# A decoder layer on one core: where the turn of the second norm's rows stands in odd attention steps

## The chip, the core and the metric

The kernel runs on one core of a Trainium2 chip. The core has five engines with a queue of instructions each: PE (TensorE, matrix products into PSUM banks; its weight loads are shown apart as PEld), DVE (VectorE), ACT (ScalarE), POOL (GpSimd) and SP, which issues transfers. An engine takes its queue strictly in the written order. An instruction that waits for a semaphore holds everything that is behind it on its own engine. The metric is device microseconds of one execution. Before the change the median of three runs is 983.84 us (981.8 to 984.11).

## The reference, cut to what matters

The input is 32 sequences of 128 tokens with 256 channels. Three blocks follow each other, each with a residual and a layer norm:

```
x = layernorm(x + retention(x))            # 16 heads of 16, decay mask, group norm
x = layernorm(x + attention(x, ctx))       # causal softmax, 16 heads
x = layernorm(x + experts(x))              # 8 experts, the best 2 of each token
```

The retention multiplies the scores q k by a decay per head and normalises its whole output by one mean and variance of the sequence. The attention takes its queries from the first norm's rows and its keys and values from ctx. The experts' router needs the second norm's rows, turned so that channels lie on the partitions: `logits = x2 @ router.T`. Each token's two best experts and its place in their lists follow from the logits, and the place of a sequence's tokens depends on how many tokens of the sequences before went to each expert.

## The kernel before, in words

The attention part works through 32 steps, one new sequence per step, with four sequences in flight: step k does the retention of sequence k, the query-major scores of sequence k-1, the softmax and values of k-2, and the second norm and router of k-3 (the list places of k-4). The expert part follows with 37 slots of 256 rows. It is not touched.

The order on each engine is written out by hand in a function `step(k)` per engine, with a branch for even and one for odd k. Semaphores carry the dependences; there is no scheduler. On PE an odd step runs, in this order: ret_scores(k), att_back(k-3), the projection of the next keys (prep_k, in pairs of sequences), x1_turn(k-1), att_proj(k-3), qx(k-1), att_scores(k-2), ret_values(k), rank(k-4), the projection of the next queries (prep_q), gn_mean(k), y_back(k), max_scores(k-1), x2_turn(k-3), att_values(k-2), logits(k-3), prep_v(k+1), o_turn(k-2), max_turn(k-1). What the names in this stretch stand for:

- gn_mean (L605): two sums of the retention output become mean and mean square, for DVE's gn_moments (L1285).
- y_back (L611): two turns (transposes, 128 x 128) of the retention output y_raw into bank_g.
- max_scores (L647, L651): the query-major scores, 32 products on 32 rows of the array each, and 16 products that add the causal mask. They serve only to find each query's largest score: DVE reduces them (att_max, L1269, four reductions), copies the maxima (max_twice, L1275), and PE turns these in max_turn (L664).
- x2_turn (L722): two turns of the second norm's rows into bank ps_f. It waits for x2_done (DVE's L1343 has written the rows) and, but for the first sequence, for rank_read of the sequence before, since the same bank holds the two rank tables (L736, L737) until DVE has read them in put (L1367, L1368). ACT copies the turned rows out (L1060), and logits (L728) uses them.
- att_values (L690): weights times values. o_turn (L700) turns its output; att_norm on DVE (L1324) divides it.

On DVE an odd step runs ret_decay (L1264), ln2_stats (k-3), ln2_norm (L1343), x_low (L1256), gn_moments(k) (L1285), put(k-4) (L1367 to L1372), gn_centre (L1292), four att_max(k-1) (L1269), lg_out (L1348), ln1_stats, max_twice (L1275), ln1_sum, att_norm(k-2), ln1_norm (L1315, the first norm's rows x1), max_split, pick. In an even step put stands ahead of ln2_norm and gn_moments. In an even step PE runs max_scores ahead of gn_mean, so that there x2_turn stands right behind y_back already.

On POOL a step holds the power for the second norm (L1703), the masks of the weights (L1667), the powers of the group norm and of the first norm, and the sends of rows to the experts' lists. From step 20 to 27 it also splits a piece of the first expert's weights at the end of each step (L1761).

Of the kernel before, what the change touches and what calls it, by code (L numbers as in the profile page):

```python
# [63 lines left out]
def decoder_kernel(nc, x, turned, kv_blocks, w_qkv, gn_scale, gn_shift, wq_t, wk_t, wv_t, wo_t, bo,  # L64
# [7 lines left out]
    with ctx:  # L72
# [242 lines left out]
        def pair_run(stage, m, *more):  # L315
            if 0 <= m < B // 2:
                stage(m, *more)

        def run(stage, c, *more):
            if c.exists():  # L320
                stage(c, *more)
# [179 lines left out]
        def _(pe):  # L501
# [242 lines left out]
            def step(k):  # L744
                odd = k % 2
                if not odd:
                    run(ret_scores, At(k))
                    run(att_back, At(k - 3))
                    run(x1_turn, At(k - 1))
                    pair_run(prep_kx, k // 2)  # L750
                    run(qx, At(k - 1))
                    run(att_proj, At(k - 3))
                    run(att_scores, At(k - 2))
                    run(ret_values, At(k))
                    run(rank, At(k - 4))
                    run(max_scores, At(k - 1))
                    run(gn_mean, At(k))
                    run(y_back, At(k))
                    run(x2_turn, At(k - 3))
                    run(att_values, At(k - 2))  # L760
                    run(logits, At(k - 3))
                    run(prep_v, At(k + 1))
                    run(o_turn, At(k - 2))
                    run(max_turn, At(k - 1))
                if odd:
                    run(ret_scores, At(k))
                    run(att_back, At(k - 3))
                    pair_run(prep_k, (k + 1) // 2)
                    if k == B - 1:
                        pe.wait_ge(s["v_out"], B)  # L770
                        pe.sem_inc(s["rows_turned"], EVER)
                        turn_rows(0)
                    run(x1_turn, At(k - 1))
                    run(att_proj, At(k - 3))
                    run(qx, At(k - 1))
                    run(att_scores, At(k - 2))
                    run(ret_values, At(k))
                    run(rank, At(k - 4))
                    pair_run(prep_q, (k + 1) // 2)
                    if k == B - 1:  # L780
                        fc0(0)
                    run(gn_mean, At(k))
                    run(y_back, At(k))
                    run(max_scores, At(k - 1))
                    run(x2_turn, At(k - 3))
                    run(att_values, At(k - 2))
                    run(logits, At(k - 3))
                    run(prep_v, At(k + 1))
                    if k == B - 1:
                        fc0(1)  # L790
                    if k < B - 1:
                        run(o_turn, At(k - 2))
                        run(max_turn, At(k - 1))
# [7 lines left out]
            def turn_rows(g):  # L801
                pe.wait_ge(s_rows, 16 * (g + 1))
                for k in range(NCH):
                    for half in range(HALVES):
                        last = tr(ps_xs(g)[:, k * SLOT + half * P:k * SLOT + (half + 1) * P],
                                  rows[:, half, k * P:(k + 1) * P], ident)
                last.then_inc(s["rows_turned"], 1)
# [52 lines left out]
            def fc0(j):  # L860
                if j == 0:
                    pe.wait_ge(s["w_ready"], HC)
                    pe.wait_ge(s["xs_ready"], 1)
                fc(0, j, w_hi[0], w_lo[0])
# [24 lines left out]
            def drain():  # L889
# [38 lines left out]
                proj0(7)  # L928

            steps(step, between)  # L930
            drain()
            slot(1, 0, rank_out)
# [967 lines left out]
```

## Time and profile before

| | |
|---|---|
| median of three runs | 983.84 us |
| profiled execution, its own time | 983.55 us |
| its span (first to last instruction) | 981.6 us |
| mean granted TensorE clock | 0.974 of full speed |
| PE busy | 920.4 us, 94% of the span |
| DVE busy | 687.0 us, 70% |
| ACT busy | 607.2 us, 62% |
| POOL busy | 463.8 us, 47% |
| chain that ended last: PE's share | 70% |
| attention, steps 3 to 30 | 55.8 to 474.0 us of the span |

The profile shows one execution. A timeline row gives the start, the time until the last of the merged instructions ended, the engine, the line of the kernel, the operation, what it writes and reads, and the shapes; brackets at the end give the idle time of that engine just before, and what ended it. Matrix products are pipelined: their rows overlap, so that the distance between two starts says what PE's queue spends on a piece, not the shown duration. A turn of 128 x 128 shows as a matrix product with the identity, which lies in the tile small.

### The profile page before, as it was taken

The numbers are of one execution on the slowest core, as the hardware profiler recorded it, in microseconds if no ns is written. First come the engines' busy times: TensorE is split into PE (matmuls) and PEld (weight loads), VectorE is DVE, ScalarE is ACT, GpSimd is POOL, SyncE is SP. The second block draws the span as 40 slices with busy tenths as digits, with TensorE's granted clock in tenths as the row PEclk, the third lists the DMA queues.
The fourth block names the chain that finished last, engine by engine and source line by source line (L and its number), as shares of the span: only waits on it lengthen the run. The fifth ranks groups of instructions, "written<-read, shape, count | busy, mean of one in ns | idle before, by whom it ended". The sixth has DMA issues, their size and how long they took to land.

```text
span 981.6 us, 28963 instructions
## 1 busy us (share of the span) xinstructions
PE 920.4 (94%) x10333; PEld 813.8 (83%) x10333; DVE 687.0 (70%) x1977; ACT 607.2 (62%) x1531; POOL 463.8 (47%) x767
## 2 busy tenths in 40 slices
PE   6899999999999999999988999999999999999950
PEld 4788888888888888888777999999999999999950
DVE  3577888888888888988754677575755775665536
ACT  3556657656656666566565577576765675665536
POOL 0246667677667777676745422222222322222223
PEclk7999999999999999999999999999999999999985
DMA  8111141112111111113012452523435433523228
GB/s 281 45 39 56 56 148 43 59 56 67 56 56 41 60 56 56 56 41 124 24 39 51 119 139 44 140 46 70 116 54 134 99 85 56 132 44 48 43 39 336
DMA packets 57359, 79.85 MB, mean 81 GB/s; under 512 B 5728, under 2 KB 46048, under 8 KB 57120
## 3 DMA queue, kind: packets, MB, share of 16 engines
q1 hardware_dynamic: 41504, 58.50, 18.5%
q0 software_dynamic: 13536, 18.16, 10.8%
q10 hardware_dynamic: 2208, 1.73, 0.6%
q8 instruction: 67, 1.10, 0.5%
q14 instruction: 44, 0.36, 0.1%
HBM read 52.10 MB, written 29.71 MB: 83 GB/s over the span
## 4 chain that ended last, share of the span: by engine, by line
PE 70%; DVE 11%; ACT 7%; issue 6%; POOL 3%; DMA 2%; ACTq 0%; DVEq 0%; SPq 0%; POOLq 0%
PE bank L824 16%; PE bank L838 11%; PE bank L511 9%; PE bank L840 5%; PE bank L673 3%; PE bank L647 3%; PE bank L573 3%; PE bank L714 2%; PE bank L626 2%; PE bank L690 2%; PE bank L598 2%; DVE row_max L1269 2%; ACT h_f L1167 2%; PE bank L593 1%; ACT last_out L1239 1%
## 5 line engine op out<-in xcount | busy, mean ns | idle before, releaser
L1727 POOL DMA_INDIRECT residual_sum<-y_w,meta_i x72 | 115.6, 1606 | 298.8 <-DVE y_w L1539 271.9
L824 PE MATMUL bank<-xs_hi,w_both 128*128 128x256 f32 x1152 | 242.0, 287 | 0.7 <-ACT h_f L1167 0.4
L1161 ACT ACTIVATE h_parts<-bank,bfc_s 128x256 fp32r<-128x256 f32 x288 | 140.1, 486 | 152.8 <-PE bank L824 150.1
L1497 DVE TENSOR_TENSOR h_parts<-h_f,h_parts 128x256 fp32r<-128x256 f32 x288 | 121.3, 425 | 139.4 <-ACT h_f L1167 136.8
L838 PE MATMUL bank<-w_both,h_parts 128*128 128x512 f32 x544 | 200.0, 398 | 1.1 <-DVE h_parts L1497 1.1
L824 PEld LDWEIGHTS bank<-xs_hi,w_both 128*128 128x128 f32 x1152 | 191.3, 190 | 8.7 <-issue 1.5
L824 PE MATMUL bank<-xs_lo,w_both 128*128 128x256 f32 x576 | 162.7, 283 | 0.0
L840 PE MATMUL bank<-w_both,h_parts 128*128 128x256 f32 x544 | 153.0, 281 | 0.0
L1167 ACT ACTIVATE h_f<-bank,bfc_s 128x256 f32<-128x256 f32 x288 | 139.4, 484 | 3.9 <-DVE h_parts L1497 3.4
L838 PEld LDWEIGHTS bank<-w_both,h_parts 128*128 128x128 f32 x544 | 102.5, 188 | 19.9 <-DVE h_parts L1497 3.7
L824 PEld LDWEIGHTS bank<-xs_lo,w_both 128*128 128x128 f32 x576 | 109.6, 190 | 0.0
L840 PEld LDWEIGHTS bank<-w_both,h_parts 128*128 128x128 f32 x544 | 102.7, 189 | 0.0
L1667 POOL TENSOR_SCALAR_AFFINE_SELECT att_p<-att_p 128x512 f32<-128x512 f32 x128 | 82.2, 671 | 6.4 <-ACT att_p L1047 6.3
L1269 DVE TENSOR_REDUCE row_max<-bank 128x4 f32<-128x512 f32 x128 | 79.4, 681 | 4.8 <-PE bank L651 4.8
L1264 DVE TENSOR_TENSOR ret_p<-bank,decay 128x512 f32<-128x512 f32 x128 | 79.3, 683 | 3.7 <-PE bank L573 3.7
L1717 POOL DMA_INDIRECT sent_rows<-x_row,pos x64 | 64.2, 1003 | 20.1 <-issue 14.7
L1047 ACT ACTIVATE att_p<-bank 128x512 f32<-128x512 f32 x128 | 66.1, 603 | 10.8 <-PE bank L678 10.8
L673 PE MATMUL bank<-qx_own,kxT 32*128 32x256 f32 x512 | 44.8, 401 | 0.0
L647 PE MATMUL bank<-kxT,qx_own 32*128 32x128 f32 x1024 | 44.7, 287 | 0.0
L511 PE MATMUL bank<-h_parts,wqk_hi 128*128 128x256 f32 x128 | 39.8, 311 | 4.5 <-DVE xc_lo L1256 3.8
L1011 ACT ACTIVATE v_ret<-bank 128x256 f32<-128x256 f32 x32 | 12.3, 384 | 47.6 <-PE bank L511 47.6
L1703 POOL TENSOR_TENSOR l2rstd<-l2var,small 128x1 f32<-128x1 f32 x32 | 18.1, 565 | 49.1 <-DVE l2var L1335 48.4
(185 smaller groups left out, 2197.3 us busy)
## 6 DMA issues: line engine op xcount, KB each, us to landing
rows<-sent_rows SPq DMA_DIRECT2D x37, 258.0 KB, 2.7
xc_raw<-in_turned SPq DMA_DIRECT2D x32, 256.0 KB, 2.8
w_raw<-in_w_fc SPq DMA_DIRECT2D x8, 1024.0 KB, 5.1
w_raw<-in_w_proj SPq DMA_DIRECT2D x8, 1024.0 KB, 7.6
x_t<-in_x SPq DMA_DIRECT2D x32, 128.0 KB, 2.2
residual_sum<-x_row SPq DMA_DIRECT2D x32, 128.0 KB, 1.7
last_in<-residual_sum SPq DMA_DIRECT2D x7, 512.0 KB, 7.1
result<-last_out SPq DMA_DIRECT2D x7, 512.0 KB, 3.0
```

The source lines that it names most:

```text
L511: last = mm(to, left, right, start=(n == 0), stop=(n == len(passes) - 1))
L673: mm(ps_s[r][:, at], kxT[c.n // 2 % 2][tile(r), k, c.n % 2 * T:(c.n % 2 + 1) * T], qx_own[c.r % 2][tile(r), k, :, :].rearrange("p j t -> p ...
L824: last = mm(ps_h(g, j), w[:, at:at + P], v[:, k, :], start=(n == 0), stop=(n == 3 * NCH - 1))
L838: mm(ps_sum[half][:, :], h_hi[j % 4][:, cols], w[:, :, at:at + C], start=(j == 0), stop=False)
L840: last = mm(to, h_lo[j % 4][:, cols], w[:, 0, at:at + C], start=False, stop=(j == HC - 1))
L1161: A(h_hi[j % 4][:, :], ps_h(g, j), ACT.Gelu_apprx_tanh, bias=bias)
L1167: A(h_f[j % 2][:, :], ps_h(g, j), ACT.Gelu_apprx_tanh, bias=bias)\
L1264: V.tensor_tensor(ret_p[:, r, :], ps_s[r][:, :], decay[:, r, :], ALU.mult)\
L1269: V.reduce_max(row_max[:, r, 0:HPT], ps_s[r][:, :].rearrange("p (h s) -> p h s", s=T), AX.X)\
L1497: V.tensor_tensor(h_lo[j % 4][:, :], h_f[j % 2][:, :], h_hi[j % 4][:, :].bitcast(f32), ALU.subtract).then_inc(s["h_split"], 1)
L1667: G.affine_select(out=att_p[:, r, :], in_=att_p[:, r, :], pattern=[[0, HPT], [1, T]], base=0, channel_multiplier=-1, compare_op=ALU.is_ge, ...
L1727: G.indirect_dma_start(total, bass.IndirectOffsetOnAxis(meta_i[:, half:half + 1], 0), y_w[:, half, :], None, compute_op=ALU.add)\
```

## The change

In the odd branch of PE's step, `x2_turn(k - 3)` is moved from behind `max_scores(k - 1)` to ahead of it, right behind `y_back(k)`. Nothing else is changed, and the instructions on DVE, ACT, POOL and SP stand in the same order as before. The diff:

```diff
@@ -781,8 +781,8 @@
                         fc0(0)
                     run(gn_mean, At(k))
                     run(y_back, At(k))
+                    run(x2_turn, At(k - 3))
                     run(max_scores, At(k - 1))
-                    run(x2_turn, At(k - 3))
                     run(att_values, At(k - 2))
                     run(logits, At(k - 3))
                     run(prep_v, At(k + 1))
```

The instructions on PE from gn_mean to logits in odd step 5, the first odd one in which x2_turn has both of its waits, before the change; the names of semaphores waited for stand in brackets:

```order
360 L605 MATMUL bank<-y_sums,small 128x2 [waits y_sums]
361 L611 MATMUL bank<-small,y_raw 128x128 [waits qx_out]
362 L611 MATMUL bank<-small,y_raw 128x128
363 L647 MATMUL bank<-kxT,qx_own 128x128 [waits att_exp,qx_out]
366 L651 MATMUL bank<-bits 128x4x32 x16
367 L722 MATMUL bank<-small,x_row_0 128x128 [waits rank_read,x2_done]
368 L722 MATMUL bank<-small,x_row_0 128x128
369 L690 MATMUL bank<-att_p,v_att 32x128 [waits gn_moments,att_masked]
371 L728 MATMUL bank<-rt_s,x2T 128x8 [waits x2_T_out]
```

The same instructions after the change:

```order
360 L605 MATMUL bank<-y_sums,small 128x2 [waits y_sums]
361 L611 MATMUL bank<-small,y_raw 128x128 [waits qx_out]
362 L611 MATMUL bank<-small,y_raw 128x128
363 L722 MATMUL bank<-small,x_row_0 128x128 [waits rank_read,x2_done]
364 L722 MATMUL bank<-small,x_row_0 128x128
365 L647 MATMUL bank<-kxT,qx_own 128x128 [waits att_exp,qx_out]
368 L651 MATMUL bank<-bits 128x4x32 x16
369 L690 MATMUL bank<-att_p,v_att 32x128 [waits gn_moments,att_masked]
371 L728 MATMUL bank<-rt_s,x2T 128x8 [waits x2_T_out]
```

The two turns, with their waits for rank_read and x2_done, now stand between y_back and the 48 products of max_scores. The same move is made in all 15 odd steps from 3 to 31.

On DVE, whose order is the same before and after, this is the stretch of an odd step in which rank_read is raised (by L1368):

```order
228 L1343 TENSOR_SCALAR x_row_0<-x_pre,l2mv,l2rstd 128x256 [waits total_stored2,sent2,ln2_rstd]
229 L1256 TENSOR_TENSOR xc_lo<-xc_raw,h_parts 128x512 [waits xc_high]
230 L1285 COPY gm<-bank 128x2 [waits gn_mean]
231 L1367 TENSOR_TENSOR place<-bank,filled 128x8 [waits ranked]
232 L1368 TENSOR_TENSOR filled<-bank,filled 128x8 [waits put_chain]
233 L1369 TENSOR_TENSOR place<-hot,place 128x16
234 L1372 TENSOR_REDUCE pos<-place 128x2 [waits put_chain]
235 L1292 SCALAR_TENSOR_TENSOR y_c<-bank,gm,gnw 128x256 [waits put_chain,y_back,gn_moments]
236 L1269 TENSOR_REDUCE row_max<-bank 128x4 [waits max_scores] x4
```

Nothing moved here; the copy that waits for gn_mean stands ahead of the instruction that x2_turn waits for, and the reductions that wait for max_scores stand behind it.

## Rows read from the trace of the kernel before

**Rows 1.** Stretches: us, busy us (instructions) of PE, PEld, DVE, ACT, POOL; clock, DMA.

```profile
22.00:490.00 468.00, 459.19 (x7022) 389.71 (x7019) 382.18 (x1081) 294.48 (x790) 314.95 (x634) 1.00 0.18 60
262.24:277.60 15.36, 15.36 (x235) 13.30 (x234) 12.64 (x40) 10.24 (x28) 10.75 (x23) 1.00 0.22 72
413.50:429.62 16.12, 15.76 (x234) 13.33 (x233) 13.43 (x39) 11.30 (x30) 11.89 (x26) 1.00 0.21 67
```

**Rows 2.** Timeline of PE, odd step 17 and into step 18: start, us, instruction.

```profile
271.92 0.42 PE L611 MATMUL bank<-small,y_raw 128*128 128x128 f32 x2
272.27 1.17 PE L647 MATMUL bank<-kxT,qx_own 32*128 32x128 f32 x32
273.27 0.40 PE L651 MATMUL bank<-bits 32*128 32x128 bf16 x16
273.60 0.44 PE L722 MATMUL bank<-small,x_row 128*128 128x128 f32 x2
273.97 1.08 PE L690 MATMUL bank<-att_p,v_att 128*32 128x128 f32 x32
...
277.39 0.27 PE L664 MATMUL bank<-small,row_max 128*128 128x128 f32 x1
...
278.95 0.38 PE L617 MATMUL bank<-small,x 128*128 128x128 f32 x2
...
282.44 0.71 PE L673 MATMUL bank<-qx_own,kxT 32*128 32x256 f32 x7
```

**Rows 3.** Timeline of DVE, odd step 17 and into step 18.

```profile
272.37 0.17 DVE L1368 TENSOR_TENSOR filled<-bank,filled 128x8 f32<-128x8 f32 x1
...
273.68 2.48 DVE L1269 TENSOR_REDUCE row_max<-bank 128x4 f32<-128x512 f32 x4 [0.17 <-PE bank L651]
...
277.01 0.16 DVE L1275 COPY row_max<-row_max 128x16 f32<-128x16 f32 x1
...
278.35 0.41 DVE L1315 TENSOR_SCALAR x<-x_pre,l1mv,l1rstd 128x256 f32<-128x256 f32 x1
...
280.06 2.48 DVE L1264 TENSOR_TENSOR ret_p<-bank,decay 128x512 f32<-128x512 f32 x4
```

**Rows 4.** Timeline of PE, odd step 27.

```profile
423.53 1.17 PE L647 MATMUL bank<-kxT,qx_own 32*128 32x128 f32 x32
...
425.08 0.41 PE L722 MATMUL bank<-small,x_row 128*128 128x128 f32 x2 [0.15 <-DVE filled L1368]
...
429.36 0.33 PE L664 MATMUL bank<-small,row_max 128*128 128x128 f32 x1 [0.21 <-DVE row_max L1275]
```

**Rows 5.** Timeline of DVE, odd step 27.

```profile
421.65 1.90 DVE L1343 TENSOR_SCALAR x_row<-x_pre,l2mv,l2rstd 128x256 f32<-128x256 f32 x1 [1.67 <-POOL l2rstd L1703]
...
424.76 0.17 DVE L1368 TENSOR_TENSOR filled<-bank,filled 128x8 f32<-128x8 f32 x1
...
425.83 2.48 DVE L1269 TENSOR_REDUCE row_max<-bank 128x4 f32<-128x512 f32 x4
...
429.15 0.16 DVE L1275 COPY row_max<-row_max 128x16 f32<-128x16 f32 x1
```

**Rows 6.** Chain that ended last: start, us, what; odd step 17, even step 18.

```profile
273.67 0.37 PE bank L722 x2
...
287.92 0.22 PE bank L722 x2
```

**Rows 7.** Waits of PE, 55 to 480 us: us in total, times, longest.

```profile
PE bank L722 <- DVE filled L1368: 0.7, 4, 0.2
```

**Rows 8.** Two stretches around a fall of the clock, as rows 1; a wait.

```profile
489.60:493.04 3.44, 1.60 (x12) 1.28 (x12) 2.17 (x8) 1.87 (x6) 1.96 (x2) 1.00 0.22 77
493.04:496.45 3.41, 3.41 (x16) 2.58 (x17) 1.20 (x9) 2.53 (x6) 0.00 (x0) 0.50 0.00 0
...
42.69 0.33 PE L664 MATMUL bank<-small,row_max 128*128 128x128 f32 x1 [1.67 <-DVE row_max L1275]
```

**Rows 9.** Timeline of DVE, odd step 3.

```profile
65.79 0.16 DVE L1285 COPY gm<-bank 128x2 f32<-128x2 f32 x1 [0.81 <-PE bank L605]
```

## The prediction

> **What bounds the kernel now.** I read the page first, then each engine's timeline over one odd and one even attention step, then the waits of PE and the chain that ended last. The reader is to see by windows that PE is busy for 459.19 of the 468 us of the steady attention part, that odd step 17 lasts 15.36 us with PE busy throughout, and odd step 27 lasts 16.12 us with PE busy 15.76 [rows 1]. So in attention PE's own queue is the clock of the work, and everything that makes PE stand in its queue is paid unless a later wait had already cost the same time. The change moves two transposes per odd step inside that queue and nothing on any other engine, so the question is which waits they bring with them and what is queued behind them.
>
> **What the moved step waits for.** x2_turn(k-3) waits for x2_done(k-3) and, from step 5 on, for rank_read(k-4), which is raised by the second instruction of put(k-4) on DVE (L1368). In an odd step DVE runs that put after gn_moments(k), and gn_moments waits for gn_mean(k) on PE, two instructions before the place to which x2_turn moves. So the wait cannot be over when PE comes there: DVE must still copy the moments and run two small operations of put. Today the query-major scores (32 matmuls L647 and 16 L651) fill that time. After the change they stand behind the wait.
>
> **A common odd step (17).** PE issues the two turns of y_raw at 271.92, the scores at 272.27, x2_turn at 273.60, att_values at 273.97, max_turn (L664) at 277.39 [rows 2]. On DVE L1368 ends at 272.37 + 0.17 = 272.54, and in step 27, where PE does wait for it, L722 starts 425.08 - (424.76 + 0.17) = 0.15 us behind its end [rows 3 to 5]. After the change x2_turn therefore starts at 272.54 + 0.15 = 272.69 and PE stands 0.42 us from 272.27. A pair of turns ahead of the scores takes 272.27 - 271.92 = 0.35, so the scores start at 273.04, which is 0.77 later than now.
>
> Two things wait behind them. PE's own queue: att_values comes 1.33 after the scores' start (x2_turn does today), at 274.37, or 0.40 later, and the same 0.40 reaches max_turn. DVE: att_max(k-1) (L1269) starts today at 273.68, after an idle 0.17 that ended with the scores, so it moves by the whole 0.77, and so does all that is behind it: L1275 from its end at 277.17 to 277.94, x1 (L1315) from its end at 278.76 to 279.53, ret_decay (L1264) likewise [rows 3]. PE's max_turn waits for L1275; in step 27 it starts 0.05 behind it (429.15 + 0.16 to 429.36) [rows 4, 5]. So max_turn starts at 277.99 in place of 277.39: 0.60 late. Then x1_turn (L617) needs x1: step 17's L617 at 278.95 stands 0.19 behind x1's end, so it absorbs a little and ends 0.6 to 0.7 late; a few us on, the scores of att_scores need the last ret_decay, which ends 0.77 late and today ends (280.06 + 2.48 = 282.54) about when PE gets there (L673 from 282.44) [rows 2, 3]. The step costs between 0.40 (PE alone, if DVE's delay were all slack) and 0.77 (DVE's whole delay); I take 0.70, near the upper end, because three of DVE's results are met in a row with 0.2 us of slack or less.
>
> **The late odd steps (21, 23, 25, 27).** In four odd steps PE already waits for L1368 [rows 7]. There the second norm's rows are held up (L1343 after 1.67 us for the POOL power, a single instruction of 1.90 us beside POOL's masks), and L1368 ends at 424.93 [rows 5]. x2_turn cannot start earlier than today's 425.08, while the scores start today at 423.53 [rows 4]. After the change PE stands from 423.53 to 425.08, 1.55 us, and the scores start at 425.43: 1.90 late. They take 1.40 to their end (272.27 to 273.27 + 0.40 in step 17 [rows 2]), and DVE starts right at that end there (273.68), so att_max starts at about 426.83 in place of 425.83 [rows 5]: 1.00 late. max_turn already waits for DVE in this step (0.21 idle [rows 4]), so no slack is left there and the step costs 1.00. By PE's queue alone: att_values at 425.43 + 1.33 = 426.76, 1.34 late, of which the 0.21 that PE stands at max_turn today is given back: 1.13, the upper end.
>
> **The two other odd steps.** Step 3 turns row 0, which has no rank_read to wait for, and on DVE the copy of the moments (L1285), which is queued behind the rows of x2, starts there after an idle 0.81 us that gn_mean ended [rows 9]: the rows are there before PE comes. The scores only trade places with the turns: 0.35 later for DVE, slack 0.2 at max_turn; 0 to 0.35, taken 0.25. Step 31 has no max_turn behind it, so PE's own 0.40 is the upper end and 0 the lower; taken 0.2.
>
> **Nothing else is priced.** The step issues no DMA, and the copy of x2T on ACT comes earlier, which nobody waits for: logits stand behind att_values, whose second of PE work hides it, and lg_out on DVE stands behind att_max. Since x1 on DVE, the send on POOL and PE all shift alike, POOL's late masks in steps 22 to 28 give nothing back.
>
> **Sum.** Of 15 odd steps 13 have the wait, four of them late: 9 x 0.70 + 4 x 1.00 + 0.25 + 0.2 = 10.75 us. The profiled execution took 983.55 us (span 981.6, 1.95 around it), 0.29 below the shown median of 983.84. 983.55 + 10.75 = 994.3 us. Bounds of this case: 9 x 0.40 + 4 x 1.00 = 7.6, so 991.2; 9 x 0.77 + 4 x 1.13 + 0.35 + 0.40 = 12.2, so 995.8. Own range: 990.5 to 996.
>
> **Rivals.**
> (a) The wait costs nothing and the neighbourhood gains. In the chain the turn of x2 takes 0.37 behind the scores (odd step 17) and 0.22 behind the turns of y_raw (even step 18) [rows 6]. If rank_read were there in time, 15 x 0.15 = 2.2 us would be won: 981.3 us, faster. It needs L1368 0.27 us earlier in a common step and 1.40 in a late one, and no instruction ahead of it is removed. 3%. The Trainium skill (TensorEngine Tiling (Array Packing), Key Properties) says that a change of tiling mode drains the TensorE; moving x2_turn saves one such change per odd step, and by that rule alone the sum would be this rival's. The trace agrees with the rule by the 0.37 against 0.22; it is the wait that the rule leaves out.
> (b) PE's queue alone counts: DVE's later att_max is swallowed by slack that I do not see. Then the sum is the lower bound, 7.6 us, and 991.2. Against it: L1275 ends 0.22 before max_turn starts. 10%.
> (c) The delays vanish in later waits altogether: within 0.3% of now, at about 985. Against it: PE has almost no idle time in which to give them back. 6%.
> (d) The clock. From 489.60 to 493.04 PE was busy 1.60 of 3.44 us, and in the next stretch the granted clock is 0.50, that is 1.2 in place of 2.4 GHz [rows 8]. It stayed at 1.00 over a single wait of 1.7 us early in the attention part (at 42.69; 1.00 from 22 to 490) [rows 1, 8]. The late steps would stand 1.55 us. If each were followed by such a stretch of 3.41 us at half, four times 1.7 us are added: 994.3 + 6.8 = 1001.1. 7%. The Trainium skill (TensorE: Matmul & The Clock Gate, Part 1) says that the clock falls after an idle stretch; this trace shows the same at 493.04, and whether 1.55 us is enough no row decides.
>
> **How the numbers follow.** My case has 74%, (a) 3%, (b) 10%, (c) 6%, (d) 7%. About 0.3%, 3 us, is what a measurement of this kernel can tell from no change: 980.9 to 986.8 is same. Slower: 74 + 10 + 7 = 91%; same: 6%; faster: 3%. (a) is at the edge of its band, counted as faster. The range reaches from below (b), 989.5, to 998.5, part of the way to (d), where only some of the late steps would lose the clock.
>
> **What would show it.** Right: PE idle before L722 ended by DVE's L1368 in 13 odd steps, about 0.4 us in nine and 1.5 in four; odd step 17 some 0.6 to 0.7 us longer; L1269 starting about 0.77 later against L611; even steps unchanged; PEclk 1.00 from 22 to 490 us. Wrong: L722 starting right behind L611 without a wait, odd steps of the same length, or even steps that get shorter by what the odd ones lose.

## The result and the profile after

The change makes the kernel slower: 996.92 us median (995.08 to 1000.0, four runs) against 983.98 before, ratio 1.0137, 95% interval 1.012 to 1.0153. Run twice more, on other occasions, it gave 1.0114 (1.0097 to 1.013) and 1.0135 (1.0107 to 1.0162). The forecast was 994.3 us.

The profiled execution of after took 1000.0 us, the longest of its four. Stretches of it as in [rows 1] (us, busy us and instructions of PE, PEld, DVE, ACT, POOL, granted clock, DMA): odd step 17, even step 18, odd step 27, odd step 21.

```profile
268.06:284.02 15.96, 15.59 (x234) 13.31 (x233) 12.50 (x39) 10.38 (x29) 10.74 (x23) 1.00 0.21 69
284.02:298.19 14.17, 14.17 (x222) 11.94 (x221) 12.02 (x35) 8.30 (x24) 9.92 (x20) 1.00 0.13 39
424.69:441.82 17.13, 15.58 (x234) 13.30 (x234) 13.51 (x39) 11.05 (x30) 11.90 (x26) 1.00 0.19 63
328.36:346.88 18.52, 16.93 (x234) 14.43 (x233) 13.85 (x39) 10.76 (x29) 11.73 (x25) 0.91 0.17 59
```

Step 17 took 15.36 us before and takes 15.96; step 27 took 16.12 and takes 17.13 [rows 1]. PE's busy time is lower than the step by about what it now stands. Step 21 lost a further 1.3 us (17.20 and 17.21 in the two later executions), and its granted clock is 0.91: a part of it ran at half. What is called the clock theory below deals with it.

PE in step 17 after the change (timeline, the same instructions as [rows 2]):

```profile
277.72 0.42 PE L611 MATMUL bank<-small,y_raw 128*128 128x128 f32 x2
278.47 0.41 PE L722 MATMUL bank<-small,x_row 128*128 128x128 f32 x2 [0.34 <-DVE filled L1368]
278.81 1.17 PE L647 MATMUL bank<-kxT,qx_own 32*128 32x128 f32 x32
279.81 0.40 PE L651 MATMUL bank<-bits 32*128 32x128 bf16 x16
280.14 1.08 PE L690 MATMUL bank<-att_p,v_att 128*32 128x128 f32 x32
...
283.77 0.33 PE L664 MATMUL bank<-small,row_max 128*128 128x128 f32 x1
...
285.38 0.42 PE L617 MATMUL bank<-small,x 128*128 128x128 f32 x2
```

DVE in the same step (as [rows 3]):

```profile
278.16 0.17 DVE L1368 TENSOR_TENSOR filled<-bank,filled 128x8 f32<-128x8 f32 x1
...
280.23 2.48 DVE L1269 TENSOR_REDUCE row_max<-bank 128x4 f32<-128x512 f32 x4 [0.92 <-PE bank L651]
...
283.55 0.16 DVE L1275 COPY row_max<-row_max 128x16 f32<-128x16 f32 x1
...
284.89 0.41 DVE L1315 TENSOR_SCALAR x<-x_pre,l1mv,l1rstd 128x256 f32<-128x256 f32 x1
```

L722 starts 0.14 us behind the end of L1368 (278.16 + 0.17). From L611 on, the scores start 1.09 later where they started 0.35 later before: 0.74 late. DVE's reductions start where the scores end, and DVE idles 0.92 us for them in place of 0.17. max_turn (L664) starts 0.06 behind the end of L1275, and 6.05 behind L611 in place of 5.47: 0.58 late. PE's own queue explains 0.37 of that (att_values, L690, comes 2.42 behind L611 in place of 2.05), and the wait for DVE's maxima the rest. x1_turn (L617) starts 0.08 behind x1's end (284.89 + 0.41); it is that close, but PE shows no idle time there.

Late step 27, PE and then DVE (as [rows 4, 5]):

```profile
434.36 0.41 PE L611 MATMUL bank<-small,y_raw 128*128 128x128 f32 x2
436.27 0.41 PE L722 MATMUL bank<-small,x_row 128*128 128x128 f32 x2 [1.49 <-DVE filled L1368]
436.61 1.17 PE L647 MATMUL bank<-kxT,qx_own 32*128 32x128 f32 x32
...
441.56 0.33 PE L664 MATMUL bank<-small,row_max 128*128 128x128 f32 x1
```

```profile
435.95 0.17 DVE L1368 TENSOR_TENSOR filled<-bank,filled 128x8 f32<-128x8 f32 x1
...
438.02 2.48 DVE L1269 TENSOR_REDUCE row_max<-bank 128x4 f32<-128x512 f32 x4 [0.92 <-PE bank L651]
...
441.35 0.16 DVE L1275 COPY row_max<-row_max 128x16 f32<-128x16 f32 x1
```

The wait is 1.49 us, and counted from the start of the step everything from the maxima on is 1.00 late (L1269 at 13.33 us in place of 12.33). The waits of PE from 55 to 495 us (total, times, longest) sum it up; [rows 7] had 0.7 us in 4 times:

```profile
PE bank L722 <- DVE filled L1368: 9.1, 13, 1.6
```

### The profile page after: what moved, and what is told of

Same layout as the page of the kernel before. It is cut to its first block, busy times and chain, and to the rows that moved or that the text cites. A ratio compares the mean times of both kernels' runs of the same rounds, so it can differ in the third digit from the quotient of the medians.

```text
span 997.3 us, 28963 instructions
## 1 busy us (share of the span) xinstructions
PE 929.2 (93%) x10333; PEld 820.3 (82%) x10333; DVE 686.2 (69%) x1977; ACT 604.7 (61%) x1531; POOL 464.8 (47%) x767
## 4 chain that ended last, share of the span: by engine, by line
PE 71%; DVE 12%; ACT 7%; issue 6%; POOL 3%; DMA 1%; ACTq 0%; DVEq 0%; SPq 0%; POOLq 0%
PE bank L824 16%; PE bank L838 11%; PE bank L511 9%; PE bank L840 5%; PE bank L647 3%; PE bank L673 3%; PE bank L690 3%; PE bank L573 2%; PE bank L714 2%; DVE row_max L1269 2%; PE bank L626 2%; PE bank L598 2%; ACT h_f L1167 2%; PE bank L593 1%; ACT last_out L1239 1%
## 5 line engine op out<-in xcount | busy, mean ns | idle before, releaser
L1269 DVE TENSOR_REDUCE row_max<-bank 128x4 f32<-128x512 f32 x128 | 79.4, 681 | 15.8 <-PE bank L651 15.8
L1703 POOL TENSOR_TENSOR l1rstd<-l1var,small 128x1 f32<-128x1 f32 x32 | 17.6, 549 | 59.0 <-DVE l1var L1309 58.9
L1051 ACT ACTIVATE att_o<-bank 128x512 f32<-128x512 f32 x32 | 19.1, 597 | 38.2 <-PE bank L690 38.2
```

The lines of the kernel that those rows point to most:

```text
L1269: V.reduce_max(row_max[:, r, 0:HPT], ps_s[r][:, :].rearrange("p (h s) -> p h s", s=T), AX.X)\
```

## The experiments

**The changed kernel again, twice.** No edit.

> The changed kernel once more. Wait theory (PE stands at x2_turn until DVE's second put instruction, and the scores, DVE's maxima and all behind them start late): odd steps 5 to 19 and 29 again 15.98 us and steps 23 to 27 17.13 us, total 995 to 998 us. Clock theory (a good part of the loss is the clock falling at half speed behind the long waits of the late steps): the fall inside step 21 and the long halves behind step 31 come back at the same places in this execution; if they are accidents of the one profiled execution, they move or go away while the step times stay.

> The changed kernel once more, as the reference on the same chip for the run before: 995 to 997 us, steps as before; clock theory: again one stretch at half clock in or right behind one of the steps 21 to 27.

Medians 995.17 and 997.13 us. From the start of step 5 to the start of step 31 the three profiled executions of the changed kernel took 399.83, 399.88 and 399.79 us, before 388.60: 11.2 us more each time. The common odd steps are 15.97 to 16.00 us and three late ones 17.13 to 17.21 in all three. One late step is longer, but not the same one: step 21 in the first, step 27 in the two others (18.47 and 18.45). The falls of the clock from step 31 on and one in step 2, ahead of any moved instruction, come and go: the first execution had a stretch of 3.4 us at half clock at 44.1 us, the other two had none there. So of the first execution's 15.7 us over before, about 1.4 (step 2) and 2.9 (from step 31 on) are accidents of that execution; from step 31 on the two others took 506.67 and 507.74 us, before 507.58.

**rank_read earlier, with the changed order (e2) and the old one (e3).** In DVE's odd step, in both, `put` goes ahead of `x_low` and `gn_moments`:

```diff
                     run(ln2_norm, At(k - 3))
+                    run(put, At(k - 4))
                     if k >= 0:
                         pair_run(x_low, (k + 2) // 2, 1)
                     run(gn_moments, At(k))
-                    run(put, At(k - 4))
```

> The changed order on PE, and on DVE in odd steps put(k-4) moved from behind gn_moments to ahead of the split of the next input, so that rank_read is raised about 1.5 us earlier. Wait theory: in the common odd steps no PE idle before x2_turn, step 15.35 to 15.5 us; in the late ones rank_read at about 10.4 us of the step, a wait of 0.4 in place of 1.5, step 16.1 to 16.4; total 984 to 987 us. Position theory (the loss comes from the scores standing behind the two turns, and from DVE's maxima behind those, whatever is waited for): the odd steps stay 0.4 us or more above before, total 990 us or more.

> The order of before on PE with the same move of put on DVE, to tell what that move does by itself. Wait theory: 983 to 985 us, the four waits of 0.15 us before x2_turn in the late steps gone and nothing else changed; x2_turn behind the scores never waits. If the move of put itself won or lost 2 us or more, the run before this one would have to be read against this one, not against the kernel before.

Measured: 984.21 us with the changed order (ratio 1.0001, 0.9981 to 1.0022) and 984.28 with the old one (1.0001, 0.999 to 1.0012). In the medians the move of put is worth nothing by itself, and with it no cost of the change is left, with PE's order left as changed. So the wait is what costs, and the position theory (990 us or more) falls. The medians tell this to about 2 us. The steps tell more: from the start of step 5 to the start of step 31, e2 and e3 took

```profile
85.22:475.00 389.78, 386.75 (x5903) 328.93 (x5902) 326.31 (x937) 247.18 (x671) 274.30 (x556) 1.00 0.20 65
86.91:474.61 387.70, 385.72 (x5904) 328.88 (x5903) 326.73 (x937) 248.68 (x671) 273.69 (x555) 1.00 0.20 65
```

Before took 388.60 there. The move of put by itself saves 0.9 us, most of it in the late steps, which no longer wait for rank_read (15.91 to 16.02 us in place of 16.12 to 16.19). Against e3 the changed order still costs 2.1 of its 11.2 us: 0.11 in a common odd step, about 0.07 in the even one behind it, and 0.10 to 0.12 in the late steps, where L722 still waits 0.38 to 0.47 us. Step 17 of e2 on PE and on DVE:

```profile
272.88 0.42 PE L611 MATMUL bank<-small,y_raw 128*128 128x128 f32 x2
273.13 0.38 PE L722 MATMUL bank<-small,x_row 128*128 128x128 f32 x2
273.44 1.17 PE L647 MATMUL bank<-kxT,qx_own 32*128 32x128 f32 x32
274.44 0.40 PE L651 MATMUL bank<-bits 32*128 32x128 bf16 x16
274.77 1.08 PE L690 MATMUL bank<-att_p,v_att 128*32 128x128 f32 x32
...
278.40 0.33 PE L664 MATMUL bank<-small,row_max 128*128 128x128 f32 x1
```

```profile
271.61 0.17 DVE L1368 TENSOR_TENSOR filled<-bank,filled 128x8 f32<-128x8 f32 x1
...
274.86 2.49 DVE L1269 TENSOR_REDUCE row_max<-bank 128x4 f32<-128x512 f32 x4 [0.97 <-PE bank L651]
...
278.18 0.16 DVE L1275 COPY row_max<-row_max 128x16 f32<-128x16 f32 x1
```

L1368 now ends before the turns come, and L722 follows L611 after 0.25 us. From L611 to att_values (L690) PE needs 1.89 us, where it needed 2.05 before [rows 2]: the two turns side by side do save 0.16 us of PE's queue. It is not collected: the scores end 0.21 later, max_turn is 0.05 late by DVE, and the step is 15.47 us, 0.11 over before.

**x2_turn between the products and the masks of the scores (e8).** max_scores takes a function that it calls ahead of its masks:

```diff
-            def max_scores(c):
+            def max_scores(c, between=None):
...
+                if between:
+                    between()
                 for b in range(NT):
...
-                    run(max_scores, At(k - 1))
-                    run(x2_turn, At(k - 3))
+                    run(max_scores, At(k - 1), lambda: run(x2_turn, At(k - 3)))
```

> In all odd steps x2_turn between the 32 products of the scores and their 16 masks. Wait theory: in the common steps rank_read is there by then, no idle before x2_turn; the scores end 0.35 us later, max_turn has 0.2 of slack, so 0.1 to 0.2 us per step; in the late ones PE stands about 0.6 us, the scores end at about 12.4 us of the step, where DVE is ready anyway: 0 to 0.3 us; total 985 to 987 us. Position theory (scores that end behind the two turns cost what the change costs): 992 us or more.

986.19 us (ratio 1.0033, 1.0013 to 1.0053). The total is as expected, and far from the 992 us of the position theory; the common step isn't: 15.73 us, 0.37 over before, where 0.1 to 0.2 was expected. The late steps are 0.02 to 0.04 longer than before. PE and DVE in step 17 (lines below the edit are 2 higher on PE and 1 higher on DVE):

```profile
274.60 0.41 PE L611 MATMUL bank<-small,y_raw 128*128 128x128 f32 x2
274.94 1.17 PE L647 MATMUL bank<-kxT,qx_own 32*128 32x128 f32 x32
276.05 0.44 PE L724 MATMUL bank<-small,x_row 128*128 128x128 f32 x2
276.42 0.40 PE L653 MATMUL bank<-bits 32*128 32x128 bf16 x16
...
280.38 0.33 PE L666 MATMUL bank<-small,row_max 128*128 128x128 f32 x1
```

```profile
276.84 2.48 DVE L1270 TENSOR_REDUCE row_max<-bank 128x4 f32<-128x512 f32 x4 [0.65 <-PE bank L653]
```

PE waits for nothing here, but the scores end 0.47 later, not 0.35: with the turns between them, from the first of the 32 products to the first mask it takes 1.48 us (276.42 - 274.94) where it took 1.00 [rows 2]. PE's own queue is only 0.11 late behind that (att_values 2.15 behind L611 in place of 2.04), so most of the 0.37 is DVE's. With this run there are three doses of one cause, counted in us from L611:

| step 17 | scores end | later than before | max_turn starts | later than before |
|---|---|---|---|---|
| before | 1.75 | | 5.47 | |
| e2 | 1.96 | 0.21 | 5.52 | 0.05 |
| e8 | 2.22 | 0.47 | 5.78 | 0.31 |
| after | 2.49 | 0.74 | 6.05 | 0.58 |

max_turn is late by the delay of the scores less 0.16, in all three. From step 5 to step 31 e8's profiled execution took 3.97 us more than before, while its median is only 2.0 us over before's 984.17 of that occasion; from step 31 on it was 1.7 us shorter (505.9 against 507.6 us), with one fall of the clock there ahead of the end where before had two. Whether this explains the whole difference stays open.

**Late steps alone (e4), all but the late ones (e5).** The place depends on the step:

```diff
+                    first_turn = k in (21, 23, 25, 27)      # e5: k not in (21, 23, 25, 27)
+                    if first_turn:
+                        run(x2_turn, At(k - 3))
                     run(max_scores, At(k - 1))
-                    run(x2_turn, At(k - 3))
+                    if not first_turn:
+                        run(x2_turn, At(k - 3))
```

> x2_turn ahead of the scores in steps 21, 23, 25 and 27 only, elsewhere as before. Wait theory: 1.00 us for each of the four, 988 us, other odd steps 15.36. Clock theory: besides these 4 us another 1.3 us for each fall of the clock behind a wait of 1.5 us, up to 993 us, with the granted clock at half in or behind these steps.

> x2_turn ahead of the scores in all odd steps but 21, 23, 25 and 27. Wait theory: the costs add up; nine steps of 0.63 and their even neighbours 0.05 each, 0.1 for step 3, little for step 31: about 6.3 us, 990 us, with x2_turn waiting about 0.33 us in each of the nine and at its old place in the four late ones. Clock theory: no wait longer than 0.5 us is left, so no fall of the clock between steps 5 and 30; if falls in this part go on, they do not hang on the long waits.

e4: 988.58 us, 1.0051 (1.0035 to 1.0068); its late steps are 17.22, 17.13, 17.14, 17.14 us, its other odd steps 15.35, and its one profiled execution has no fall of the clock between steps 5 and 30. e5: 990.36 us, 1.0055 (1.0038 to 1.0072); nine steps of 15.99 to 16.01 us, late ones 16.13 to 16.21, no fall either. By medians over before the parts are 4.6 and 6.2 us, together 10.8; the whole change cost 11.2 to 13.6, so that 0.4 to 2.8 us are left over. By the steps from 5 to 30 the parts are 4.06 and 6.26 us, together 10.3; the whole is 11.2, of which 1.1 is a fall of the clock (1.3 in its late step, less 0.25 in the even one behind it). So in these steps of the profiled executions the costs add up to within 0.2 us; what is left over in the medians was not placed.

**max_twice earlier, with the changed order (e6) and the old one (e7).** In DVE's odd step, in both:

```diff
+                        run(max_twice, At(k - 1))
                         run(lg_out, At(k - 3))
                     run(ln1_stats, At(k))
                     if k < B - 1:
-                        run(max_twice, At(k - 1))
                         run(ln1_sum, At(k))
```

> The changed order on PE, and on DVE in odd steps the copy of the maxima (max_twice, for which max_turn waits) ahead of lg_out and the first norm's statistics, about 1 us earlier. Chain theory (all of DVE is late, and what follows max_turn, x1 and the decayed scores, is met without slack too): max_turn only 0.37 late in place of 0.58, but x1_turn waits for DVE in its place, step and even neighbour together still 0.6 to 0.75 longer than before, total 994 to 998 us. Max_turn theory (PE's own delay of 0.37 and the one wait at max_turn are the whole cost): 0.2 to 0.25 us less per odd step, total 991 to 993 us.

> The order of before on PE with the same move of max_twice on DVE, as the reference for the run before. Both theories: common odd steps unchanged at 15.35 us; late ones, where max_turn waits 0.2 us for DVE today, up to 0.4 us shorter in that step unless x1 then binds; total 982.5 to 985 us.

The total that both theories expected of e7 was wrong: 988.24 us, 1.0032 (1.002 to 1.0045). Its odd steps came as expected (15.33 to 15.36 us, late ones 15.91 to 15.97). But the copy no longer lies inside a pause of DVE's own, x1 comes 0.20 later behind L611, and the even step behind pays it: steps 5 and 6 together 29.63 us against 29.49, and the even steps behind the late ones are 0.42 to 0.45 longer. e6: 999.05 us, 1.0147 (1.013 to 1.0164), above the 994 to 998 expected, and its reference e7 is slower than expected too. Its steps 5 and 6 together take 30.39 us, 0.76 over e7. That is as much as the change delays DVE's reductions, 0.75 (L1269 2.51 behind L611 after the change, 1.76 before). The end of step 17 of e6 on PE and on DVE:

```profile
283.30 0.27 PE L664 MATMUL bank<-small,row_max 128*128 128x128 f32 x1
283.50 1.15 PE L573 MATMUL bank<-q_own,qkT 32*128 32x256 f32 x16
284.73 0.44 PE L707 MATMUL bank<-small,att_n 128*128 128x128 f32 x2
285.25 0.44 PE L617 MATMUL bank<-small,x 128*128 128x128 f32 x2
```

```profile
282.44 0.17 DVE L1275 COPY row_max<-row_max 128x16 f32<-128x16 f32 x1
...
284.25 0.42 DVE L1324 TENSOR_TENSOR att_n<-bank,rden 128x256 f32<-128x256 f32 x1
284.79 0.41 DVE L1315 TENSOR_SCALAR x<-x_pre,l1mv,l1rstd 128x256 f32<-128x256 f32 x1
```

max_turn has 0.69 us of slack here, but L707 starts 0.06 behind the end of att_n and L617 0.05 behind x1. The wait taken from max_turn stands at the next two turns. So the max_turn theory (991 to 993 us) falls: DVE's whole chain is late, and freeing one link frees nothing.

**PE filled in the late steps (e9).** Eighteen small products, whose results nothing reads, stand ahead of y_back in the four late steps:

```diff
                     run(gn_mean, At(k))
+                    if k in (21, 23, 25, 27):
+                        pe.wait_ge(s["qx_out"], k)
+                        for _ in range(18):
+                            mm(bank_g[:, 0:P], ones_b, before_b, start=True, stop=True)
                     run(y_back, At(k))
```

> The changed kernel with 18 small products (bf16, 128 columns, results unused) on PE ahead of y_back in steps 21, 23, 25 and 27, so that about 1 of the 1.55 us that PE stands there is filled; rank_read and with it x2_turn come no earlier. Wait theory alone: late steps stay at 17.13 us each, as long as the clock is full. Clock theory for the rest: in the two executions of the changed kernel seen so far one of the four late steps lost another 1.3 us to a stretch at half clock; with PE filled there are no falls between steps 5 and 30, and the median is 1 to 1.5 us below that of the changed kernel on the same chip. If falls in the late steps go on, the standing of PE is not what brings them.

995.06 us (ratio 1.0112, 1.0088 to 1.0136) against 997.13 for the changed kernel on the same chip (1.0135, 1.0107 to 1.0162): the intervals overlap, so in time the gain is not shown. Around the fall of the clock in step 27 of e1, two stretches (columns as above):

```profile
430.20:433.60 3.40, 1.91 (x19) 1.54 (x21) 3.12 (x8) 2.31 (x8) 2.46 (x8) 1.00 0.23 74
433.60:437.00 3.40, 3.40 (x72) 3.09 (x74) 1.49 (x3) 0.30 (x1) 2.43 (x8) 0.50 0.04 8
```

PE stood 1.49 us in the first, and the second ran at 1.2 in place of 2.4 GHz. Step 27 of e9, PE and then the step (lines of DVE are 4 higher than before: L1372 here is L1368 there; L786 is the fill):

```profile
433.36 1.17 PE L786 MATMUL bank<-bits 128*128 128x128 bf16 x18
434.36 0.39 PE L611 MATMUL bank<-small,y_raw 128*128 128x128 f32 x2
435.28 0.41 PE L722 MATMUL bank<-small,x_row 128*128 128x128 f32 x2 [0.53 <-DVE filled L1372]
```

```profile
423.70:440.85 17.15, 16.56 (x254) 14.29 (x254) 13.52 (x39) 11.06 (x30) 11.90 (x26) 1.00 0.21 64
```

The standing is 0.53 in place of 1.49 us, the step as long as the others of its kind, and no late step of this execution has a fall. Five profiled executions held the four long waits unfilled: the three of the changed kernel had exactly one fall behind them each, and e4 and e6 had none. In step 21 of e6, for one, PE stood as long, and the clock of the step stayed at 1.00 (the wait, then the step):

```profile
340.16 0.41 PE L722 MATMUL bank<-small,x_row 128*128 128x128 f32 x2 [1.56 <-DVE filled L1368]
```

```profile
328.48:345.46 16.98, 15.42 (x234) 13.31 (x233) 13.45 (x37) 10.81 (x29) 11.50 (x24) 1.00 0.19 64
```

So 3 of 20 such waits were followed by a fall. Between the starts of steps 5 and 31 no other fall stands: all three came 0.5 to 1.1 us behind the start of L722 that ended such a wait, and none came in the seven executions without them (before, e2, e3, e5, e7, e8, e9). That fits the clock theory; but two of five unfilled executions had no fall either, so one execution with the fill does not prove that the fill keeps the clock up.

## Why the prediction was right

- **The wait.** PE waits for L1368 in 13 steps, 0.34 us in the common one where 0.42 was worked out from 272.27, 1.49 in the late one where 1.55 was. The starts are right to 0.04 us: L722 at 10.41 us of step 17, forecast 272.69 - 262.24 = 10.45; at 11.58 us of step 27, forecast the same. e2 shows that this wait is the cause of most of the cost: with it shortened or gone, 2.1 of the 11.2 us are left for the place and for the short waits of the late steps.
- **The common step.** Forecast 0.70 with ends 0.40 and 0.77. Measured 0.61 to 0.67 in the odd step, and about 0.05 in the even one behind it ("even steps unchanged" was wrong by that). DVE's chain sets the price, by the table of doses and by e6, so rival (b), PE's queue alone, falls: that queue is 0.37 late. The forecast took 0.70 because three of DVE's results are met without slack; in the changed kernel PE is held by the first of them, max_turn, and x1_turn is seen to wait only when that one is freed (e6). The slack at max_turn is 0.16; the forecast's 0.77 - 0.60 had 0.17.
- **The late step.** Forecast 1.00; 16.13 became 17.13 in steps 23, 25 and 27 of the first execution.
- **Steps 3 and 31.** Forecast 0.25, measured 15.59 against 15.47, 0.12. The 0.2 for step 31 can't be told from the scatter behind it.
- **Rival (a).** Its price per step on PE was right (0.16 against 0.15), but e2 shows that it would not have made the kernel faster even with rank_read in time: DVE waits for the scores, and they still end 0.21 later. What the prediction says rank_read lacks, 0.27 and 1.40 us, is 0.15 too little in both: L722 starts 0.15 behind the end of L1368, so that L1368 would have had to come 0.42 and 1.55 earlier.
- **Rival (d)** was mis-sized rather than wrong, as far as three falls tell. The clock fell in one of four late steps in each execution of the changed kernel, not in all, and cost 1.3 us where 1.7 was forecast; so "PEclk 1.00 from 22 to 490 us" failed as a sign. The even step behind gave 0.25 back (14.57 against 14.83 in step 22): there att_values waits 0.4 us for POOL's masks in place of 0.6. The prediction had PE and POOL shift alike; while PE ran at half, they did not.
- **The sum.** 10.3 us were forecast for steps 5 to 30; 11.2 came, of which about 1.1 is the one fall of the clock. The term missing from 994.3 is that fall; the sum also starts from the profiled execution, 0.4 below the median before. Between this and the medians of 11.2 to 13.6 over before stay up to 2 us that I can't place: by the three profiled executions they lie in the start and from step 31 on, where the falls differ between executions. The prediction states two ranges: its sum says 990.5 to 996, the paragraph on the numbers 989.5 to 998.5, with room for a part of rival (d). Two of the three medians, 996.92 and 997.13, lie outside the first, and all lie inside the second. So the wait and its price per step are right by the rows; the narrower range left no room for a fall of the clock, and its upper end was too low.
- **Rival (c)** falls: no later wait gave anything back in the common steps, and the even steps behind them grew.

## What to carry to other kernels

Before an instruction is moved up on an engine's queue, look at what it waits for, where the other engine raises that, and what will stand behind it: here 48 products that another engine was waiting for. A long piece of work ahead of a wait is its cover, and its price is the distance from the new place to the semaphore, paid by whichever engine waits for the covered work. Where a queue is to be rearranged, the producer has to come forward first (e2). A gain of 0.16 us on the busiest engine is nothing if the engine that it feeds gets its input later.

## What the runs showed of the hardware

Executions of one and the same program differ in when TensorE's clock falls. In three executions of the changed kernel the half stretches ahead of step 31 began at 44.1 and 341.1 us; at 433.6; and at 433.9. From step 31 on they began at 504.9 and 532.2 (6.8 and 10.2 us long), at 529.2 (6.8), and at 529.5 (6.8); besides these, each execution ends at half clock for its last 31 to 33 us, before as well. All late steps hold the same wait of about 1.5 us; it was followed by a fall in one of four here, and in 3 of 20 with e4 and e6. The fall at 44.1 stands right behind the wait of max_turn in step 2 that [rows 8] shows without a fall (1.67 us before, 1.68 here). With PE's order of before, in e3, the same wait has a fall behind it too (the wait, then the stretch, columns as in [rows 1]):

```profile
42.81 0.33 PE L664 MATMUL bank<-small,row_max 128*128 128x128 f32 x1 [1.68 <-DVE row_max L1275]
```

```profile
44.10:47.50 3.40, 3.29 (x19) 3.17 (x16) 3.40 (x7) 0.90 (x2) 0.73 (x1) 0.50 0.03 7
```

So one and the same wait is followed by a fall in one execution and not in the next. This makes a good part of the scatter of several us between executions: the first of the three was at half clock 13.6 us longer than the second, the stretch at the end left out, and took 5.9 us more. Steps without a fall repeat to about 0.04 us.

Turns next to turns are cheaper than turns between products of another shape: 0.25 us from L611 to L722 in e2, against 0.35 from L611 to the scores and 0.37 from x2_turn to the values that follow it, before [rows 2].
